# A transformer block on one core: the transfers of the keys are issued from ScalarE's queue instead of the sync engine's

## The chip, the core and the metric

The kernel runs on 1 core of one Trainium2 chip. The metric is device microseconds of one execution. Before the change three runs took 1652.53 to 1654.51 us, median 1653.11.

## What is computed

Per batch element (16 of them, each 512 positions by 128 channels): x plus half of a spiking feed-forward layer, plus attention, plus half of the same feed-forward layer again.

```python
x = x + 0.5 * ffn(layernorm(x), W_fc, W_proj)
x = x + attn(layernorm(x), w_qkv, w_out, b_out)   # 16 heads of 64, causal, ALiBi slopes
x = x + 0.5 * ffn(layernorm(x), W_fc, W_proj)
# attn: q, k, v = split(x @ w_qkv); softmax(q*SCALE @ k.T - slope*|i-j|, causal) @ v; @ w_out + b_out
# ffn:  y = relu(x @ W_fc.T)**2 @ W_proj.T; 5 steps of mem = 0.9*mem + y - (mem > 1); mean of (mem > 1)
```

## The kernel before

A **block** is one batch element (b, 16 of them). Its 16 heads are worked in 8 **pairs** (p). A pair has one **slot** (s) in which TensorE makes its scores, and a slot has 6 **beats** (k). The steady state is about 99 us per block. Per beat each engine works off a fixed list written out by hand: TensorE makes one tile of scores (`scores`, L394 and L395), transposes probabilities of the pair before (L408), multiplies probabilities with values of the pair before that (L423), and does a piece of side work (table `SIDE`, L58): the projections of q, k and v, both feed-forward layers and the output. VectorE adds the ALiBi bias and takes the row maximum (`bias_max`, L610). ScalarE makes the exponentials (`exps`, L874, each followed by a read of the accumulator) and copies out of PSUM (L885, L892, L902, L908). GpSimd normalises (L1012). The order of ScalarE's parts within a beat is "STAE": side copies, turned tiles, attention copy, exponentials.

Each float32 operand of the scores is a high part and a low part. Queries and keys of pair p+1 are projected in slot p. ScalarE copies the high part (L902), VectorE subtracts for the low part (L727 for q, L734 for k). Each result holds two heads, one in partitions 0 to 63 (top) and one in 64 to 127 (low), and the scores want high and low parts of ONE head stacked over the 128 partitions. Six transfers per pair from SBUF to SBUF do that. All are issued by the sync engine, in the function `place`:

- `low_queries`: waits for the low part of q, then 2 transfers (L311), 256 KB each; semaphore `s_twice[par][1]`.
- `low_keys`: waits for the high part of k, 1 transfer (L316), waits for the low part, 1 transfer (L318), 128 KB each; semaphore `s_keys[par][1]`.
- `top_queries`: waits until both transfers of `low_queries` have landed, then 1 transfer of 256 KB (L322); `s_twice[par][0]`.
- `top_keys`: waits until both of `low_keys` have landed, then 1 transfer of 128 KB (L327); `s_keys[par][0]`.

The order is low, low, top, top, with queries ahead of keys where `q_first(p)` says that q is projected first. A wait in this list holds back all that comes after it. TensorE waits for both "[1]" semaphores ahead of beat 0 of the pair's slot (head 1) and for both "[0]" semaphores ahead of beat 2 (head 0):

```python
                elif i == NT - 1:
                    pe.wait_ge(s_twice[p % 2][first], twice_no(b, p, first))
                    pe.wait_ge(s_keys[p % 2][first], keys_no(b, p, first))
```

The beats in which k is projected are 1, 1, 3, 2, 0, 1, 0, 2 for slots 0 to 7 (table `SIDE`).

Of the kernel before, what the change touches and what calls it, by code (L numbers as in the profile page):

```python
# [7 lines left out]
F32 = mybir.dt.float32  # L8
F32R = mybir.dt.float32r

P = 128
B, N, C = 16, 512, 128
HEADS, DH = 16, 64
# [3 lines left out]
PAIRS = HEADS // 2  # L17
# [9 lines left out]
BEATS = len(TILES)  # L27
# [20 lines left out]
def place_of(h, j):  # L48
# [9 lines left out]
SIDE = [  # L58
    (0, 1, "k", 0, 0), (0, 1, "q", 0, 0), (0, 4, "v", 0, 0), (0, 4, "t1", 0, 1), (0, 5, "v", 1, 0),
    (1, 0, "fc1", 0, 1), (1, 1, "k", 0, 0), (1, 2, "q", 0, 0), (1, 4, "fc1", 1, 1), (1, 4, "fc1", 2, 1),  # L60
    (1, 5, "out", 0, -1),
# [19 lines left out]
def macaron_kernel(nc: bass.Bass, x, w_qkv, w_out, b_out, w_fc, w_proj, out):  # L81
    ctx = ExitStack()
    with ctx:
# [50 lines left out]
        keys = sb("keys", [P, 2, 2, N], F32R)  # L134
        k_lo = sb("k_lo", [P, N], F32R)
# [11 lines left out]
        def weights_twice(kind, low, h):  # L147
# [9 lines left out]
        s_keys = [[sem(f"s_keys_{n}{h}") for h in range(2)] for n in ("even", "odd")]  # L157
# [9 lines left out]
        s_q, s_qhi, s_qlo, s_k, s_khi, s_klo, s_v, s_vals = (  # L167
            sem(n) for n in ("s_q", "s_qhi", "s_qlo", "s_k", "s_khi", "s_klo", "s_v", "s_vals"))
# [26 lines left out]
        def qk_no(b, p):  # L195

            return b * PAIRS + p
# [5 lines left out]
        def keys_no(b, p, h):  # L203

            return (b * (PAIRS // 2) + (p + 1) // 2) * (16, 32)[h]
# [63 lines left out]
                slot(B - 1, s, (B - 1) % 2, (-1, 0))  # L269
            tail()  # L270

        def q_first(p):

            return [kind for s, _, kind, _, _ in SIDE if s == (p - 1) % PAIRS and kind in "qk"] == ["q", "k"]

        def side_at(s, k, offsets):

# [8 lines left out]
        def _(sp):  # L286
# [13 lines left out]
            def place(b, p):  # L300

                top, low = slice(0, DH), slice(DH, P)
                par = p % 2
                def low_queries():
                    sp.wait_ge(s_qlo, qk_no(b, p))
                    for rows in (top, low):  # L310
                        sp.dma_start(queries[rows, par, 1, :, :].bitcast(F32),  # L311
                                     queries[low, par, 0, :, :].bitcast(F32)).then_inc(s_twice[par][1], 16)

                def low_keys():
                    sp.wait_ge(s_khi, qk_no(b, p))
                    sp.dma_start(keys[top, par, 1, :].bitcast(F32), keys[low, par, 0, :].bitcast(F32)).then_inc(s_keys[par][1], 16)  # L316
                    sp.wait_ge(s_klo, qk_no(b, p))
                    sp.dma_start(keys[low, par, 1, :].bitcast(F32), k_lo[low, :].bitcast(F32)).then_inc(s_keys[par][1], 16)  # L318

                def top_queries():  # L320
                    sp.wait_ge(s_twice[par][1], twice_no(b, p, 1))
                    sp.dma_start(queries[low, par, 0, :, :].bitcast(F32),  # L322
                                 queries[top, par, 0, :, :].bitcast(F32)).then_inc(s_twice[par][0], 16)

                def top_keys():
                    sp.wait_ge(s_keys[par][1], keys_no(b, p, 1))
                    sp.dma_start(keys[low, par, 0, :].bitcast(F32), k_lo[top, :].bitcast(F32)).then_inc(s_keys[par][0], 16)  # L327

                if q_first(p):
                    low_queries()  # L330
                    low_keys()
                    top_queries()
                    top_keys()
                else:
                    low_keys()
                    low_queries()
                    top_keys()
                    top_queries()

            def slots(b, par, last):  # L340

# [521 lines left out]
        def _(act):  # L863
# [30 lines left out]
            def high_half(n, kind, i, b, s, par):  # L894
# [33 lines left out]
                elif kind in ("y1", "y3"):  # L928
# [6 lines left out]
                        wait(act, s_x1, b + 3 if not isinstance(b, int) else min(b + 3, B))  # L935
                    act.copy(ysb[:, i * 2 * C:(i + 1) * 2 * C], src[:, 0:2 * C]).then_inc(s_ysb[w], 1)

            def slot(b, s, par, offsets):
                for k in range(BEATS):
                    for part in ACTORDER[s][k]:  # L940
                        if part == "S":
                            for n, kind, i, off, ss in side_at(s, k - 1, offsets):
                                high_half(n, kind, i, b + off, ss, (par + off) % 2)
                        elif part == "T":
                            for t in range(len(TRUNS)):
                                if TBEAT[s][t] == k and exists(*before(b, s, 1)):
                                    turned_out(*before(b, s, 1), t)
                        elif part == "A" and k == ATTBEAT[s] and exists(*before(b, s, 2)):
                            att_out(*before(b, s, 2), par if s >= 2 else 1 - par)
                        elif part == "E" and exists(b, s):  # L950
                            exps(b, s, k)
# [143 lines left out]
```

## Time and profile before

| | |
|---|---|
| median of 3 runs | 1653.11 us |
| the profiled execution | 1654.96 us, of which the span of instructions is 1653.2 us |
| TensorE (PE) busy | 96% of the span |
| TensorE weight loads (PEld) | 78% |
| ScalarE (ACT) | 78% |
| VectorE (DVE) | 71% |
| GpSimd (POOL) | 57% |
| mean granted TensorE clock | 0.989 |
| transfers queries<-queries | 381 issues, 256 KB each |
| transfers keys<-k_lo | 254 issues, 128 KB each |
| transfers keys<-keys | 127 issues, 128 KB each |

Busy shares tell which engine has room; they don't tell which wait ends last. The issue of a DMA isn't counted as busy. "SPq" is the sync engine's queue, "ACTq" ScalarE's sequencer. A wait put down to "issue" is one for which the profile shows no releaser; a landing of a DMA can be behind it. Matmul ends are modelled.

### The profile page before, as it was taken

Reading aid. Unit: us, or ns where it says so; the run is one execution under the profiler, and the core shown is the slowest. Engines: PE = TensorE matmul, PEld = TensorE weight load, DVE = VectorE, ACT = ScalarE, POOL = GpSimd, SP = SyncE. Lnnn points to the kernel's source line nnn. Section 1 sums busy time; section 2 is a strip of 40 time slices with the busy share of each in tenths; the row PEclk is TensorE's granted clock in tenths of the full one; section 3 lists DMA queues with packets and bytes.
Section 4 is the critical chain, followed back from the end, with each engine's and each line's share of the span. In section 5 each row is a group of like instructions: output and inputs, shape, how many; then the busy total and the mean of one; then the engine's idle time right before and its main releaser. Section 6 shows DMA issues by size and latency. Waiting matters only on the chain.

```text
span 1653.2 us, 34904 instructions
## 1 busy us (share of the span) xinstructions
PE 1584.1 (96%) x10922; PEld 1295.4 (78%) x10922; DVE 1180.7 (71%) x4264; ACT 1294.3 (78%) x3468; POOL 947.8 (57%) x1252
## 2 busy tenths in 40 slices
PE   6899999999999999999999999999999999999996
PEld 5777878788787887878788787887878788787775
DVE  5575785858769586785848769586785858778564
ACT  5688887878878787887878878788887878878782
POOL 2555565656656566565656656566565656656460
PEclk7999999999999999999999999999999999999998
DMA  2454544444545444544444545444544444545430
GB/s 85 86 116 93 114 102 96 100 106 93 122 87 117 90 95 100 116 104 94 102 101 95 122 87 112 91 99 100 116 104 93 104 102 96 113 88 114 96 84 14
DMA packets 80054, 163.17 MB, mean 99 GB/s; under 512 B 12800, under 2 KB 30848, under 8 KB 79744
## 3 DMA queue, kind: packets, MB, share of 16 engines
q1 hardware_dynamic: 79872, 160.94, 44.9%
q8 instruction: 90, 1.47, 0.4%
q14 instruction: 92, 0.75, 0.1%
HBM read 6.88 MB, written 4.19 MB: 7 GB/s over the span
## 4 chain that ended last, share of the span: by engine, by line
PE 78%; DVE 11%; DMA 4%; issue 4%; ACT 1%; SPq 1%; POOL 0%; DVEq 0%; POOLq 0%; ACTq 0%
PE bank L423 13%; PE bank L408 13%; PE bank L394 8%; PE bank L395 8%; PE bank L374 7%; PE bank L468 7%; PE bank L476 6%; PE bank L375 6%; PE bank L378 6%; DMA queries<-queries 4%; DVE negsc L610 2%; DVE drive L670 2%; DVE spikes L667 1%; DVE queries L727 1%; DVE negmem L673 1%
## 5 line engine op out<-in xcount | busy, mean ns | idle before, releaser
L1012 POOL TENSOR_TENSOR prob<-prob,rsum 128x512 f32<-128x512 f32 (+3 forms) x1024 | 761.7, 760 | 633.9 <-DVE rsum L619 632.9
L874 ACT ACTIVATE prob<-negsc,negmax 128x512 f32<-128x512 f32 (+3 forms) x1024 | 575.6, 565 | 108.7 <-DVE negmax L610 103.4
L610 DVE CUSTOM_DVE_ANT_0 negsc<-bank,alibi 128x512 f32<-128x512 f32 (+3 forms) x1024 | 466.4, 474 | 1.0 <-PE bank L395 0.6
L885 ACT COPY probT<-bank 128x512 f32<-128x512 f32 x640 | 362.0, 587 | 63.5 <-PE bank L408 63.5
L394 PE MATMUL bank<-keys,queries 128*128 128x256 f32 (+2 forms) x1024 | 346.7, 350 | 31.3 <-issue 26.1
L619 DVE RECIPROCAL rsum<-sums 128x1 f32<-128x1 f32 (+1 forms) x768 | 121.4, 158 | 353.1 <-PE bank L395 335.7
L408 PE MATMUL bank<-ident,prob 128*128 128x128 f32 x2560 | 364.4, 273 | 1.3 <-POOL prob L1012 1.3
L408 PEld LDWEIGHTS bank<-ident,prob 128*128 128x128 f32 x2560 | 301.0, 140 | 26.1 <-POOL prob L1012 4.8
L395 PE MATMUL bank<-keys,queries 128*128 128x256 f32 (+2 forms) x1024 | 318.6, 325 | 0.0
L423 PE MATMUL bank<-probT,vals 128*64 128x512 f32 (+3 forms) x2048 | 303.9, 439 | 0.7 <-ACT probT L885 0.7
L423 PEld LDWEIGHTS bank<-probT,vals 128*64 128x64 f32 x2048 | 135.5, 136 | 159.7 <-issue 135.4
L394 PEld LDWEIGHTS bank<-keys,queries 128*128 128x128 f32 x1024 | 194.0, 189 | 58.0 <-issue 35.9
L395 PEld LDWEIGHTS bank<-keys,queries 128*128 128x128 f32 x1024 | 194.7, 190 | 13.1
L874 ACT ACTIVATION_READ_ACCUMULATOR prob<-negsc,negmax 128x1 f32 x1024 | 199.0, 194 | 0.0
L892 ACT COPY attT<-bank 128x512 f32<-128x512 f32 x128 | 75.1, 587 | 92.3 <-PE bank L423 92.2
L1018 POOL TENSOR_TENSOR hid<-hid 128x512 f32<-128x512 f32 x120 | 129.9, 1093 | 4.0 <-ACT hid L927 3.8
L468 PE MATMUL bank<-wproj,hid 128*128 128x128 f32 x1024 | 127.5, 278 | 0.7 <-ACT hid L927 0.7
L468 PEld LDWEIGHTS bank<-wproj,hid 128*128 128x128 f32 x1024 | 119.1, 192 | 6.8 <-issue 3.0
L476 PE MATMUL bank<-wo,attT 128*128 128x128 f32 x960 | 117.0, 275 | 0.0
L476 PEld LDWEIGHTS bank<-wo,attT 128*128 128x128 f32 x960 | 113.0, 192 | 1.4 <-issue 0.2
L667 DVE SCALAR_TENSOR_TENSOR spikes<-negmem,spikes 128x512 f32<-128x512 f32 (+1 forms) x136 | 113.1, 834 | 1.2
L734 DVE TENSOR_TENSOR k_lo<-bank,keys 128x512 fp32r<-128x512 f32 x127 | 86.5, 681 | 18.5 <-ACT keys L902 17.8
(102 smaller groups left out, 2221.8 us busy)
## 6 DMA issues: line engine op xcount, KB each, us to landing
queries<-queries SPq DMA_DIRECT2D x381, 256.0 KB, 2.9
keys<-k_lo SPq DMA_DIRECT2D x254, 128.0 KB, 2.7
keys<-keys SPq DMA_DIRECT2D x127, 128.0 KB, 2.3
x_in<-in_L_attn_x_dram SPq DMA_DIRECT2D x16, 256.0 KB, 3.1
out_dram<-x SPq DMA_DIRECT2D x15, 256.0 KB, 2.4
prob<-in_L_attn_w_qkv_dram SPq DMA_DIRECT2D x1, 1536.0 KB, 9.3
wo<-in_L_attn_w_out_dram SPq DMA_DIRECT2D x1, 512.0 KB, 10.3
probT<-in_L_ffn_W_fc_dram SPq DMA_DIRECT2D x1, 256.0 KB, 3.4
```

Of the source, the lines that this page charges most:

```text
L394: pe.matmul(dst, q_hi[:, p % 2, h, rows], keys[:, p % 2, h, 0:width], start=True, stop=False)
L395: mm = pe.matmul(dst, q_lo[:, p % 2, h, rows], keys[:, p % 2, h, 0:width], start=False, stop=True)
L408: mm = pe.transpose(turn_bank[n % 2][:, col:col + P], prob[:, p % 2, h, PCOL[i] + j * P:PCOL[i] + (j + 1) * P], ident[:, :])
L423: mm = pe.matmul(pv_bank[h * DH:(h + 1) * DH, j * P:N], vals[:, (p // 2) % 2, j, (p % 2) * P + h * DH:(p % 2) * P + (h + 1) * DH], probT[: ...
L468: mm = pe.matmul(dst[:, t * C:(t + 1) * C], hid[:, i, rows], wproj[:, i, :], start=(i == 0 and t == 0), stop=(i == FC - 1), skip_group_che ...
L476: mm = pe.matmul(dst[:, 0:C], attT[:, att_at(m, par), t * P:(t + 1) * P], wo[:, m, :], start=(m == 0), stop=(m == PAIRS - 1))
L610: ins = dve.tensor_tensor_reduce(negsc[:, k % 3, col:col + WIDTH[i]], src, alibi[:, 2 * p + h, N - WIDTH[i]:N], 1.0, MASKED, ALU.add, ALU.min,
L667: ins = dve.scalar_tensor_tensor(out=spikes[:, cols], in0=mem[:, cols], scalar=sign * THRESHOLD, in1=spikes[:, cols], op0=fires, op1=ALU.add)
L874: ins = act.activation(prob[:, p % 2, h, PCOL[i]:PCOL[i] + WIDTH[i]], negsc[:, k % 3, col:col + WIDTH[i]], ACT.Exp, bias=negmax[:, p % 2, ...
L885: act.copy(probT[:, turn_slot(p, t), :], turn_bank[(len(TRUNS) * p + t) % 2][:, :]).then_inc(s_turned_out, 1)
L1012: ins = pool.tensor_tensor(pr, pr, rsum[:, p % 2, seg:seg + 1].to_broadcast([P, WIDTH[i]]), ALU.mult)
L1018: pool.tensor_tensor(hid[:, i, :], hid[:, i, :], hid[:, i, :], ALU.mult).then_inc(s_hid[w], 1)
```

## The change

The functions `low_keys` and `top_keys` leave the sync engine's program, which keeps `low_queries` and `top_queries`, in that order for every pair. ScalarE's program gets the two functions with the same waits and the same three transfers, and a dispatcher `transfers` that is called at the start of each beat, ahead of all of ScalarE's own parts. With K the beat in which k is projected (`KEYBEAT`), it calls `low_keys` at the start of beat K+2 and `top_keys` at the start of beat K+4; beats from 6 on are beats of the next slot.

```diff
--- before
+++ after
@@ -269,9 +269,7 @@
                 slot(B - 1, s, (B - 1) % 2, (-1, 0))
             tail()
 
-        def q_first(p):
-
-            return [kind for s, _, kind, _, _ in SIDE if s == (p - 1) % PAIRS and kind in "qk"] == ["q", "k"]
+        KEYBEAT = [[k for s, k, kind, _, _ in SIDE if s == slot and kind == "k"][0] for slot in range(PAIRS)]
 
         def side_at(s, k, offsets):
 
@@ -311,31 +309,13 @@
                         sp.dma_start(queries[rows, par, 1, :, :].bitcast(F32),
                                      queries[low, par, 0, :, :].bitcast(F32)).then_inc(s_twice[par][1], 16)
 
-                def low_keys():
-                    sp.wait_ge(s_khi, qk_no(b, p))
-                    sp.dma_start(keys[top, par, 1, :].bitcast(F32), keys[low, par, 0, :].bitcast(F32)).then_inc(s_keys[par][1], 16)
-                    sp.wait_ge(s_klo, qk_no(b, p))
-                    sp.dma_start(keys[low, par, 1, :].bitcast(F32), k_lo[low, :].bitcast(F32)).then_inc(s_keys[par][1], 16)
-
                 def top_queries():
                     sp.wait_ge(s_twice[par][1], twice_no(b, p, 1))
                     sp.dma_start(queries[low, par, 0, :, :].bitcast(F32),
                                  queries[top, par, 0, :, :].bitcast(F32)).then_inc(s_twice[par][0], 16)
 
-                def top_keys():
-                    sp.wait_ge(s_keys[par][1], keys_no(b, p, 1))
-                    sp.dma_start(keys[low, par, 0, :].bitcast(F32), k_lo[top, :].bitcast(F32)).then_inc(s_keys[par][0], 16)
-
-                if q_first(p):
-                    low_queries()
-                    low_keys()
-                    top_queries()
-                    top_keys()
-                else:
-                    low_keys()
-                    low_queries()
-                    top_keys()
-                    top_queries()
+                low_queries()
+                top_queries()
 
             def slots(b, par, last):
 
@@ -935,8 +915,30 @@
                         wait(act, s_x1, b + 3 if not isinstance(b, int) else min(b + 3, B))
                     act.copy(ysb[:, i * 2 * C:(i + 1) * 2 * C], src[:, 0:2 * C]).then_inc(s_ysb[w], 1)
 
+            def low_keys(b, p):
+                par, top, low = p % 2, slice(0, DH), slice(DH, P)
+                act.wait_ge(s_khi, qk_no(b, p))
+                act.dma_start(keys[top, par, 1, :].bitcast(F32), keys[low, par, 0, :].bitcast(F32)).then_inc(s_keys[par][1], 16)
+                act.wait_ge(s_klo, qk_no(b, p))
+                act.dma_start(keys[low, par, 1, :].bitcast(F32), k_lo[low, :].bitcast(F32)).then_inc(s_keys[par][1], 16)
+
+            def top_keys(b, p):
+                par, top, low = p % 2, slice(0, DH), slice(DH, P)
+                act.wait_ge(s_keys[par][1], keys_no(b, p, 1))
+                act.dma_start(keys[low, par, 0, :].bitcast(F32), k_lo[top, :].bitcast(F32)).then_inc(s_keys[par][0], 16)
+
+            def transfers(b, s, k):
+                for made, after, send in ((s, 2, low_keys), (s, 4, top_keys), (s - 1, 2, low_keys), (s - 1, 4, top_keys)):
+                    at = KEYBEAT[made % PAIRS] + after + (BEATS if made == s - 1 else 0) - (2 * BEATS if made == s - 1 else 0)
+                    if at == k:
+                        of = (b, made) if made >= 0 else (b - 1, PAIRS - 1)
+                        nxt = (of[0], of[1] + 1) if of[1] < PAIRS - 1 else (of[0] + 1, 0)
+                        if of[0] >= 0 and nxt[0] < B:
+                            send(*nxt)
+
             def slot(b, s, par, offsets):
                 for k in range(BEATS):
+                    transfers(b, s, k)
                     for part in ACTORDER[s][k]:
                         if part == "S":
                             for n, kind, i, off, ss in side_at(s, k - 1, offsets):
```

So the two calls stand at these places of ScalarE's program (slot, beat): for pair 1 (0,3) and (0,5); pair 2 (1,3) and (1,5); pair 3 (2,5) and (3,1); pair 4 (3,4) and (4,0); pair 5 (4,2) and (4,4); pair 6 (5,3) and (5,5); pair 7 (6,2) and (6,4); pair 0 of the next block (7,4) and (0,0).

## Rows read from the trace of the kernel before

**Rows 1.** The page, part 1: busy us (share of the span) and instructions of each engine.

```profile
PE 1584.1 (96%) x10922; PEld 1295.4 (78%) x10922; DVE 1180.7 (71%) x4264; ACT 1294.3 (78%) x3468; POOL 947.8 (57%) x1252
```

**Rows 2.** Waits, longest first: us in total, times, longest us.

```profile
PE bank L394 <- issue: 26.1, 18, 2.3
...
PE bank L394 <- DMA queries<-queries: 4.4, 5, 2.2
```

**Rows 3.** Timeline around one block's end: start us, us, instruction, [idle before <-releaser].

```profile
720.79 1.10 SPq L311 DMA_DIRECT2D queries<-queries  x2
...
721.94 0.61 SPq L316 DMA_DIRECT2D keys<-keys  x1
...
722.60 1.25 SPq L318 DMA_DIRECT2D keys<-k_lo  x1
...
723.59 1.03 PE L408 MATMUL bank<-ident,prob 128*128 128x128 f32 x8
...
725.03 0.46 SPq L322 DMA_DIRECT2D queries<-queries  x1
...
726.30 0.46 SPq L327 DMA_DIRECT2D keys<-k_lo  x1
...
726.37 0.47 PE L394 MATMUL bank<-keys,queries 128*128 128x512 f32 x1 [1.75 <-issue]
...
729.10 0.40 PE L394 MATMUL bank<-keys,queries 128*128 128x512 f32 x1
```

**Rows 4.** Busy us by stretch, then granted clock, DMA share, GB/s.

```profile
core 0: us, PE busy (x) PEld busy (x) DVE busy (x) ACT busy (x) POOL busy (x), PEclk, DMA share, GB/s
722.00:725.50 3.50, 2.62 (x24) 1.89 (x20) 3.50 (x14) 2.72 (x9) 1.99 (x3) 1.00 0.97 196
700.00:800.00 100.00, 98.25 (x690) 80.79 (x688) 74.31 (x270) 81.04 (x220) 59.53 (x78) 1.00 0.47 102
```

**Rows 5.** L322, one transfer of 256 KB: issue in ns, us to landing.

```profile
L322 SPq DMA_DIRECT2D queries<-queries x1: 462/462/462, 725.0 to 725.0; - x1
...
DMA to landing us min/median/max: 2.8/2.8/2.8
```

**Rows 6.** L327, one transfer of 128 KB: issue in ns, us to landing.

```profile
L327 SPq DMA_DIRECT2D keys<-k_lo x1: 461/461/461, 777.0 to 777.0; - x1
...
DMA to landing us min/median/max: 2.2/2.2/2.2
```

**Rows 7.** Timeline of slot 3 into slot 4, same block.

```profile
774.79 0.46 SPq L318 DMA_DIRECT2D keys<-k_lo  x1
...
776.10 0.59 ACT L892 COPY attT<-bank 128x512 f32<-128x512 f32 x1 [0.98 <-PE bank L423]
...
777.03 0.46 SPq L327 DMA_DIRECT2D keys<-k_lo  x1
...
778.07 0.48 PE L394 MATMUL bank<-keys,queries 128*128 128x512 f32 x1
...
779.00 0.07 DVE L610 DVE_READ_ACCUMULATOR2_ANT negmax<- 128x1 f32 x1
...
779.10 0.40 ACT L874 ACTIVATE prob<-negsc,negmax 128x128 f32<-128x128 f32 x1
...
779.80 0.19 ACT L874 ACTIVATION_READ_ACCUMULATOR prob<-negsc,negmax 128x1 f32 x1
...
780.69 0.48 PE L394 MATMUL bank<-keys,queries 128*128 128x512 f32 x1
```

**Rows 8.** A wait instruction in ScalarE's sequencer ahead of slot 4: ns, when.

```profile
L183 ACTq EVENT_SEMAPHORE  x1: 17/17/17, 779.1 to 779.1; - x1
```

**Rows 9.** Timeline of slot 3, beats 0 to 2, same block.

```profile
768.33 0.08 DVE L610 DVE_READ_ACCUMULATOR2_ANT negmax<- 128x1 f32 x1
...
769.08 0.19 ACT L874 ACTIVATION_READ_ACCUMULATOR prob<-negsc,negmax 128x1 f32 x1
...
770.62 0.48 PE L394 MATMUL bank<-keys,queries 128*128 128x512 f32 x1
```

## The prediction

> **What bounds the kernel now.** I read the page's busy times first, then the waits, then the timeline at the places the waits point to. TensorE is busy for 96% of the span, ScalarE for 78% [rows 1]; in a steady stretch of 100 us TensorE has 98.25 and ScalarE 81.04 [rows 4]. So the kernel is bound by TensorE's own work, and the end moves only by what makes TensorE wait, or stop waiting. Its largest wait is 26.1 us in 18 waits ahead of the scores (L394), and 4.4 us more are put down to the queries' transfers [rows 2]. The timeline shows where: once per block, at the turn from slot 7 to slot 0, TensorE ends its transposes near 724.62 and starts the scores at 726.37, after 1.75 us idle [rows 3]. This repeats at each of the 15 turns between blocks, so it is worth some 15 x 1.75 = 26 us. The row names "issue" as the cause, but the sync engine tells what ended it: it issues the top keys at 726.30, and it does that when the low keys have landed. TensorE started 0.07 us later on the same semaphore. The low queries had landed by 725.03, when the top queries went out. So what ends last there is the low part of the keys: the transfer issued at 722.60, behind two of queries and one of keys.
>
> At the other slots the landings come ahead of TensorE, as the short sum of all waits on L394 says. The change moves issue times, so these margins have to be looked at.
>
> **Which times move.** The new program has three things to price: when each transfer is issued, what the issue costs ScalarE, and how the transfers share the DMA engines.
>
> **When ScalarE issues.** A DMA instruction is handled by the sequencer. Does it wait until the engine has finished the instructions before it? Rows of this trace bear on that. Ahead of slot 4's first exponential ScalarE's program has a wait instruction of the sequencer, already satisfied. It ran at 779.1 [rows 8], while the engine still had the four instructions of beat 5 ahead of it, the last ending at 779.80 + 0.19 = 779.99. What happened at 779.07 was that VectorE delivered the last bias of beat 5 (779.00 + 0.07), which those four instructions wait for [rows 7]. So the sequencer passes an instruction on as soon as its semaphore is there, not when the engine is done. I take it that a DMA issue does the same, and goes out when the last semaphore before it has come.
>
> The Trainium skill says as much (Perfetto Trace Analysis, "DVE / Act Engine Instruction"): instructions go into a wait queue and an execution FIFO and the sequencer moves on. By that page the sum would be the same or a little better for ScalarE.
>
> **Low keys.** They wait for ScalarE's copy of the high part and VectorE's low part in both programs. For seven of the eight pairs these come last, or nearly, so the issue stays where it is, give or take a few tenths: no change. Pair 3 (called at beat 5) also waits for the attention copy of beat 4 in the same queue, which is about when the sync engine gets to it too.
>
> **Top keys.** They used to go out as the low keys landed. Now they also stand behind ScalarE's beat K+3. Take pair 4, called at (4,0). Today the issue is at 777.03. After, not before 779.07 + 0.03 = 779.1, two us later. A transfer of 128 KB takes 2.2 us from issue to landing [rows 6], so it lands at 781.35 at the earliest. TensorE starts the scores that need it at 780.69, without idle time [rows 7]. That is a new stall of 0.65 us, where there were 1.4 us of margin, in each of 16 blocks: 16 x 0.65 = 10.4 us. Pair 3, called at (3,1): the exponential of (3,0) waits for a bias that ends at 768.33 + 0.08 = 768.41; issue 768.45, landing 770.65 to 770.7, TensorE 770.62 [rows 9]: 0.05 us, 16 x 0.05 = 0.8 us. For the top keys of pair 0 the low keys land last today (issue 726.30) and TensorE wants them at 729.10, so landing at 728.5 leaves 0.6 us [rows 3]; unchanged. For the other five pairs the low keys land last in both programs, or the projection is two beats and more earlier relative to the slot that needs it; I cost them at nothing, and what it costs if that is wrong for one of them is the shape of pair 4 again, up to 0.65 us per block.
>
> **The stall at the block's turn.** Do the keys come sooner now that they don't queue behind the queries? All four low transfers together are 2 x 256 + 2 x 128 = 768 KB. From 722.0 to 725.5 the DMA engines are busy for 0.97 of the time and move 196 GB/s [rows 4]; 768 KB at that rate take 4.0 us, which is nearly the whole time from the first data to the last landing. TensorE needs all of it ahead of beat 0. The order in which it is moved doesn't change when the last piece lands. I cost this at nothing: neither gain nor loss.
>
> The order can delay the queries, though. If the two queues share the engines, the low queries land at up to 726.3 instead of 725.03, the top queries go out up to 1.27 us later, and need 2.8 us [rows 5]: 729.1, and up to 729.7 if the top keys' 128 KB (2.8 - 2.2 = 0.6 us, [rows 5, 6]) get in between. TensorE wants them at 729.10: 0 to 0.6 us per turn. I take 0.2, nearer the lower end because the keys start more than 1 us after the queries: 15 x 0.2 = 3 us. One queue alone can't show this, so it is a bound, not a reading.
>
> The Trainium skill has a rule for it (DMA: Bandwidth & Descriptors, "Queues, rings and completion order"): each DMA engine goes round the queues that have work, a packet at a time. By that rule the upper half of the 0 to 0.6 us would be right, and the sum some 3 to 5 us higher.
>
> **What the issue costs ScalarE.** Three issues of 0.46 us per slot [rows 6, 7] are 1.4 us, 11 us per block, against 19% idle, some 19 us per block [rows 4]. While the sequencer issues, the engine works off what it was passed before. Where the sequencer has to wait for the low part of k it runs dry: for pair 4 it is free again at 774.79 + 0.46 = 775.25, and ScalarE is some 0.7 us late; but in that beat it waits 0.98 us for TensorE anyway, up to 776.10 [rows 7]. That idle time is the cover; without it the 0.7 us would reach VectorE's and GpSimd's work and then the transposes. Lower bound nothing. Upper bound: some issues take 1.25 us when three others are in flight, as at 722.60 [rows 3]; if that happened on ScalarE in two slots without cover it would be 2 x 0.8 = 1.6 us per block, 25 us. The nearest row is that of a queue with few transfers in flight (0.46), which ScalarE's will be, so I take 1 us in all.
>
> **What the sync engine gains.** Its queue no longer holds a queries transfer behind a wait for keys. In slot 3 the top queries now wait for the low part of k. Without L318 ahead of them (774.79 to 775.25) they go out up to 0.5 us sooner and share the engines with pair 4's low keys, which then land up to 0.6 us later than 777.03, at 777.6, still ahead of 778.07 [rows 6, 7]. No gain, as TensorE waits for queries almost nowhere (4.4 us in all, [rows 2]).
>
> **The sum.** 10.4 + 0.8 + 3 + 1 = 15 us. On the profiled execution, 1654.96 us with a span of 1653.2, this gives 1670. The median of the runs is 1653.11, 1.85 us less, so the forecast is 1668 us. A measurement of this kernel can tell some 0.2% (3.3 us) from no change.
>
> **Rivals.**
>
> (1) **Forecast: late top keys.** 1661 to 1690: the lower end is pair 4 with a landing a little quicker, the upper one the full sharing (9 us) and part of the 25 us on ScalarE. Chance 0.60.
>
> (2) **Issues in line with the engine.** If a DMA goes out only after the instructions ahead of it have executed, pair 4's top keys go at 779.99 and land at 782.2, a stall of 1.5 us; pair 3's at 769.27, landing 771.5, 0.85 us [rows 7, 9]; pair 0's top keys come some 0.4 us too late. That is 2.75 x 15.7 = 43 us. On top come issue times that find no idle time, and waits of ScalarE for low keys that land after beat K+4 has begun; at 0 to 2 us per block 0 to 31 us. Time 1696 to 1728. Against it speaks the wait instruction that ran ahead [rows 8]; for it, that no DMA on ScalarE is in this trace. Chance 0.13.
>
> (3) **Two queues are faster than one.** If the engines move more when both queues feed them, the stall of 1.75 us shrinks. At most all 26 us go, less pair 4's 10.4: 1637; half of it gives 1650. For it: today's rate is 196 GB/s, and nothing in the trace says that this is a ceiling. Against: the DMA engines are already busy for 0.97 of that stretch. Chance 0.12.
>
> The Trainium skill speaks against (3) (same DMA page, "Issuing engines are not separate DMA queues"): all queues run on the same 16 engines, and a second issuer saves only issue time.
>
> (4) **No difference.** Pair 4's stall comes true only in part, or a small gain at the turn pays for it: within 3.3 us of 1653. It would also be so if TensorE could make up pair 4's wait at the next turn between blocks; I see no way, since the chain that ends there starts from TensorE's own projections in slot 7. Chance 0.15.
>
> **Chances and range.** Faster by over 0.2%: 0.12, from (3). Within 0.2%: 0.15, from (4). Slower: 0.60 + 0.13 = 0.73. The range of 1650 to 1705 takes in (1), (4), the mild half of (3), and the start of (2); some 0.2 lie outside.
>
> **What would show it.** Right: the three key transfers in ScalarE's sequencer; L327's counterpart for pair 4 issued about when the last bias of slot 3 ends, and a new idle time of some 0.65 us on TensorE ahead of the scores of beat 2 in slot 4, 16 times; the stall at the block's turn still near 1.75 us. Wrong by (2): the transfer starts at the end of the last exponential, ScalarE's idle time before L874 and L885 is mostly gone, and VectorE's and GpSimd's waits for it grow. Wrong by (3): DMA rate above 196 GB/s at the turn and an idle time there well under 1.75 us. Wrong by (4): the new idle time is there and the 1.75 us are smaller by as much.

## The result, and the profile after

The changed kernel takes 1675.66 us (median of 4 runs, 1674.57 to 1677.72), the kernel before 1652.82 in the runs beside them: ratio 1.0139, 95% interval 1.0124 to 1.0154. The profiled execution has a span of 1673.5 us, 20.3 more than before; the mean granted clock is 0.993 against 0.989, so the clock is not the cause. The lines of TensorE's, VectorE's and ScalarE's programs are 20 lower than before (GpSimd's 2 higher): L394 is L374, L408 is L388, L610 is L590, L874 is L854, L885 is L865.

The page and the list of waits:

```profile
PE 1593.1 (95%) x10922; PEld 1293.0 (77%) x10922; DVE 1178.7 (70%) x4264; ACT 1297.5 (78%) x3468; POOL 946.7 (57%) x1252
```

```profile
PE bank L374 <- issue: 25.7, 35, 1.7
...
PE bank L374 <- DMA queries<-queries: 7.1, 8, 2.2
```

TensorE waits ahead of the scores 35 times instead of 18 [rows 2], but the sum is 25.7 us instead of 26.1. So most of the new time isn't under that name. I therefore compared the start of the scores' matmuls in both traces, beat by beat, and summed, for each place (slot, beat), what it adds to the shift, over the 15 blocks that end with a turn. The differences add up to 21.5 us; ahead of the first block 3.2 us are gained, in the last block 2.3 lost, and 21.5 - 3.2 + 2.3 = 20.6 is the difference of the spans but for 0.3. (8,0) is the first beat of the next block. Worked out from the two traces:

```
place (slot,beat)                     us in 15 blocks   the prediction's term
(4,2) and (4,0), pair 4               9.4 + 1.6 = 11.0   10.4
(3,2), pair 3                         3.9                0.8
(1,0) to (1,2), (4,5) to (7,2)        3.0 + 4.8 = 7.8    1   (cost on ScalarE)
(8,0), the turn                       -0.9               3
the other places, gains and losses    -0.3
```

**Pair 4.** Timeline of slot 3 into slot 4, one block (start us, us, engine line, instruction, [idle before <-releaser]):

```profile
782.58 0.46 SPq L314 DMA_DIRECT2D queries<-queries  x1
...
782.82 0.47 ACTq L923 DMA_DIRECT2D keys<-k_lo  x1
...
786.22 0.47 PE L374 MATMUL bank<-keys,queries 128*128 128x512 f32 x1
...
787.01 0.07 DVE L590 DVE_READ_ACCUMULATOR2_ANT negmax<- 128x1 f32 x1
...
787.13 0.47 ACTq L928 DMA_DIRECT2D keys<-k_lo  x1
...
787.81 0.19 ACT L854 ACTIVATION_READ_ACCUMULATOR prob<-negsc,negmax 128x1 f32 x1
...
789.46 0.47 PE L374 MATMUL bank<-keys,queries 128*128 128x512 f32 x1 [0.40 <-issue]
```

The bias ends at 787.01 + 0.07 = 787.08, the top keys go out at 787.13, and ScalarE's engine works on the instructions ahead of them until 787.81 + 0.19 = 788.00. So the sequencer ran ahead of the engine by 0.87 us. TensorE starts at 789.46, 2.33 us after the issue, with 0.40 us idle before it. The average shift at this place is 9.4 / 15 = 0.63: nothing in the first block, 0.51 to 0.90 in the other 14. Ends of matmuls are modelled, so the starts, which the table uses, are the better measure. Another row matters here: the low keys went out at 782.82, 0.24 us behind the top queries at 782.58, which the kernel before had issued after them. Its row, 0.51 us behind the low keys of 774.79 [rows 7]:

```profile
775.30 0.59 SPq L322 DMA_DIRECT2D queries<-queries  x1
```

Counted from the scores of (4,0), the top queries went out 778.07 - 775.30 = 2.77 us ahead before, and 786.22 - 782.58 = 3.64 after, 0.87 sooner. In the list of the sync engine they had stood behind the low keys' issue and behind the wait for the low part of k; both are gone. The low keys are overtaken like this in 10 of the 15 blocks. The two transfers by themselves (issue in ns, when; us to landing):

```profile
L314 SPq DMA_DIRECT2D queries<-queries x1: 461/461/461, 782.6 to 782.6; - x1
...
DMA to landing us min/median/max: 3.1/3.1/3.1
```

```profile
L923 ACTq DMA_DIRECT2D keys<-k_lo x1: 469/469/469, 782.8 to 782.8; - x1
...
DMA to landing us min/median/max: 3.3/3.3/3.3
```

The low keys take 3.3 us; before, the top keys followed them after 777.03 - 774.79 = 2.24 [rows 7].

**The block's turn.** Timeline, the counterpart of [rows 3]:

```profile
728.61 1.10 SPq L309 DMA_DIRECT2D queries<-queries  x2
...
729.75 0.47 ACTq L921 DMA_DIRECT2D keys<-keys  x1
...
730.35 1.29 ACTq L923 DMA_DIRECT2D keys<-k_lo  x1
...
731.73 0.58 ACT L865 COPY probT<-bank 128x512 f32<-128x512 f32 x1 [1.28 <-PE bank L403]
...
732.46 0.63 PE L388 MATMUL bank<-ident,prob 128*128 128x128 f32 x4 [0.43 <-ACT probT L865]
...
732.83 0.46 SPq L314 DMA_DIRECT2D queries<-queries  x1
...
734.21 0.47 ACTq L928 DMA_DIRECT2D keys<-k_lo  x1
...
734.28 0.47 PE L374 MATMUL bank<-keys,queries 128*128 128x512 f32 x1 [1.18 <-issue]
```

Busy us by stretch, then clock, share of the DMA engines, GB/s:

```profile
729.50:733.00 3.50, 3.07 (x26) 2.05 (x22) 3.50 (x16) 1.98 (x5) 1.99 (x3) 1.00 0.93 190
```

TensorE waits 1.18 us and starts 0.07 after the issue of the top keys, as before: the low keys land last. The four low transfers have two queues now and the rate is 190 GB/s with the engines busy for 0.93, against 196 and 0.97 [rows 4]. Nothing is moved faster. The top queries go out at 732.83, 4.22 after the low ones; before it was 725.03 - 720.79 = 4.24 [rows 3]. The queries are not delayed. The issue of the second keys transfer took 1.29 us on ScalarE's queue, and the copy L865 behind it starts as it ends (730.35 + 1.29 = 731.64, 731.73). TensorE waits 0.43 us for that copy at 732.46. With the 1.18 this makes 1.61 in place of 1.75: a wait taken out of the same stall.

**ScalarE waits for landings.** `top_keys` waits until both low keys have landed. In one block (timeline, slot 0 into slot 1, pair 1's keys), and in the waits of the whole trace:

```profile
337.74 1.23 ACTq L923 DMA_DIRECT2D keys<-k_lo  x1
...
342.54 0.47 ACTq L928 DMA_DIRECT2D keys<-k_lo  x1
343.10 0.59 ACT L888 COPY vals<-bank 128x512 f32<-128x512 f32 x1 [0.98 <-DMA keys<-k_lo]
...
343.74 0.39 PE L354 MATMUL bank<-wv_hi,xa_hi 128*128 128x256 f32 x1 [1.05 <-ACT vals L888]
```

```profile
ACT xf_hi L897 <- DMA keys<-k_lo: 5.7, 4, 1.8
PE bank L388 <- ACT probT L865: 5.3, 14, 0.5
...
PE bank L354 <- ACT vals L888: 3.8, 4, 1.4
...
ACT vals L888 <- DMA keys<-k_lo: 2.3, 2, 1.3
...
ACT hid L907 <- DMA keys<-k_lo: 1.9, 3, 0.8
```

The low keys were issued at 337.74 and the top keys, which wait for them, at 342.54, 4.8 us later. Behind that wait stood the copy of values (0.98 idle), and TensorE waited 1.05 us for it. By these rows ScalarE stands 9.9 us in nine places where low keys haven't landed. Behind each of the nine TensorE shifts by 0.2 to 1.4 us, in the same block and at most five beats on: 2.5 us at (1,0) in two blocks, 2.8 at (4,5) and (5,3) in four, 1.1 at (6,2) in three, 6.4 in all. This is most of the third line of the table, but not all: 2.2 us come at (1,2) in two blocks where ScalarE stands at no landing. There TensorE waits for top queries, which the sync engine issues as before, and which took 4.5 and 4.3 us to land:

```profile
145.50 0.50 PE L374 MATMUL bank<-keys,queries 128*128 128x512 f32 x1 [0.75 <-DMA queries<-queries]
```

The first block gains 1.4 us at (1,0) and (1,1) against these losses. The same view of L923, the second transfer of low keys, over the whole trace:

```profile
L923 ACTq DMA_DIRECT2D keys<-k_lo x127: 467/469/2143, 42.6 to 1611.5; - x127
...
DMA to landing us min/median/max: 2.2/3.3/5.1
```

Most of its issues take 0.47 us, some up to 2.14, and it lands after 2.2 to 5.1 us (2.2 to 4.9 in the kernel before). A queue that only issues can bear that; in ScalarE's queue a late landing holds the copies for TensorE.

### The profile page after: what moved, and what is told of

The parts are those of the page before. It is cut to its first block, busy times and chain, and to the rows that moved or that the text cites. A ratio compares the mean times of both kernels' runs of the same rounds, so it can differ in the third digit from the quotient of the medians.

```text
span 1673.5 us, 34904 instructions
## 1 busy us (share of the span) xinstructions
PE 1593.1 (95%) x10922; PEld 1293.0 (77%) x10922; DVE 1178.7 (70%) x4264; ACT 1297.5 (78%) x3468; POOL 946.7 (57%) x1252
## 4 chain that ended last, share of the span: by engine, by line
PE 68%; DVE 13%; issue 6%; DMA 5%; ACT 5%; ACTq 1%; POOL 1%; SPq 0%; DVEq 0%; POOLq 0%
PE bank L403 12%; PE bank L388 11%; PE bank L374 8%; PE bank L375 7%; PE bank L448 7%; PE bank L354 6%; PE bank L456 6%; PE bank L355 5%; PE bank L358 5%; DMA queries<-queries 3%; DVE drive L650 2%; DVE negsc L590 2%; DMA keys<-k_lo 2%; ACT prob L854 2%; DVE negmem L653 2%
## 5 line engine op out<-in xcount | busy, mean ns | idle before, releaser
L854 ACT ACTIVATE prob<-negsc,negmax 128x512 f32<-128x512 f32 (+3 forms) x1024 | 576.0, 566 | 105.3 <-DVE negmax L590 95.9
L590 DVE CUSTOM_DVE_ANT_0 negsc<-bank,alibi 128x512 f32<-128x512 f32 (+3 forms) x1024 | 466.3, 474 | 0.8 <-issue 0.5
L865 ACT COPY probT<-bank 128x512 f32<-128x512 f32 x640 | 363.5, 590 | 101.8 <-PE bank L388 68.9
L374 PE MATMUL bank<-keys,queries 128*128 128x256 f32 (+2 forms) x1024 | 346.6, 350 | 33.0 <-issue 25.7
L388 PE MATMUL bank<-ident,prob 128*128 128x128 f32 x2560 | 366.9, 273 | 7.0 <-ACT probT L865 5.3
L388 PEld LDWEIGHTS bank<-ident,prob 128*128 128x128 f32 x2560 | 300.6, 140 | 35.1 <-issue 8.4
L374 PEld LDWEIGHTS bank<-keys,queries 128*128 128x128 f32 x1024 | 193.3, 189 | 68.2 <-issue 40.1
L854 ACT ACTIVATION_READ_ACCUMULATOR prob<-negsc,negmax 128x1 f32 x1024 | 200.9, 196 | 0.0
L714 DVE TENSOR_TENSOR k_lo<-bank,keys 128x512 fp32r<-128x512 f32 x127 | 86.4, 680 | 20.0 <-ACT keys L882 18.4
## 6 DMA issues: line engine op xcount, KB each, us to landing
wo<-in_L_attn_w_out_dram SPq DMA_DIRECT2D x1, 512.0 KB, 10.4
```

The costliest lines, as they stand in the source:

```text
L374: pe.matmul(dst, q_hi[:, p % 2, h, rows], keys[:, p % 2, h, 0:width], start=True, stop=False)
L388: mm = pe.transpose(turn_bank[n % 2][:, col:col + P], prob[:, p % 2, h, PCOL[i] + j * P:PCOL[i] + (j + 1) * P], ident[:, :])
L590: ins = dve.tensor_tensor_reduce(negsc[:, k % 3, col:col + WIDTH[i]], src, alibi[:, 2 * p + h, N - WIDTH[i]:N], 1.0, MASKED, ALU.add, ALU.min,
L854: ins = act.activation(prob[:, p % 2, h, PCOL[i]:PCOL[i] + WIDTH[i]], negsc[:, k % 3, col:col + WIDTH[i]], ACT.Exp, bias=negmax[:, p % 2, ...
L865: act.copy(probT[:, turn_slot(p, t), :], turn_bank[(len(TRUNS) * p + t) % 2][:, :]).then_inc(s_turned_out, 1)
```

## Experiments

My theory, as the result left it: pair 4's top keys are late (11 us), the rest is ScalarE standing at waits for landings and the sharing of the DMA engines. One rival: the issues themselves cost ScalarE time. Another: the turn's stall, untouched, is where a gain could have come from (rival (3) of the prediction). Every kernel computes the same. Shifts at a place are against the trace of before, over 15 blocks, worked out as above; each ratio is to the kernel before, with its 95% interval. Line numbers differ a little from kernel to kernel; the names of the tiles tell which instruction it is.

### Which step holds the loss of pair 4: one beat earlier, one beat later

```diff
+        TOPSHIFT = {3: -1}
...
+                    after += TOPSHIFT.get(made % PAIRS, 0) if send is top_keys else 0
```

`TOPSHIFT` names the slot in which a pair is made, and pair 4 is made in slot 3. Earlier:

> The changed kernel, but the top keys of pair 4 are issued one beat earlier in ScalarE's program, at the start of (3,5) instead of (4,0). Theory (late top keys): the new idle time of TensorE ahead of the scores of slot 4, beat 2 goes away, 0.6 to 0.7 us in each of 16 blocks, so 10 us less than the changed kernel's 1675.7: about 1665, ratio to before 1.0075. Rival A (each issue on ScalarE costs ScalarE time, wherever it stands): as many issues as before, so no gain, 1675, ratio 1.014. Rival B (two queues share the DMA engines and every landing is later): no gain either, 1675.

Later, with `{3: 1}`:

> The changed kernel, but the top keys of pair 4 are issued one beat later, at the start of (4,1). Theory (late top keys): the issue moves by the time between the last bias of (3,5) and that of (4,0), 0.65 us on VectorE, and TensorE's idle time ahead of slot 4, beat 2 grows by as much in each of 16 blocks: 10 us more, 1686, ratio 1.020. Rivals A and B: no change, 1675.

Later gave 1685.37 us, 1.0199 (1.0180 to 1.0219): as expected. The shift at (4,2) grew from 9.4 to 20.5 us. Waits of this kernel:

```profile
PE bank L376 <- issue: 38.3, 37, 1.7
```

The place of the call in ScalarE's program sets that stall. Earlier gave 1673.96 us, 1.0125 (1.0106 to 1.0145): far less gain than expected. The 9.4 us at (4,2) fell to 1.3, yet (4,4) lost 7.9, some 0.87 us in each of nine blocks. Waits and timeline of the earlier one:

```profile
ACT vals L890 <- DMA keys<-k_lo: 11.5, 11, 1.2
```

```profile
581.92 0.46 SPq L316 DMA_DIRECT2D queries<-queries  x1
...
582.15 0.47 ACTq L925 DMA_DIRECT2D keys<-k_lo  x1
...
585.51 0.47 ACTq L930 DMA_DIRECT2D keys<-k_lo  x1
...
586.08 0.59 ACT L890 COPY vals<-bank 128x512 f32<-128x512 f32 x1 [1.06 <-DMA keys<-k_lo]
```

The top keys were called earlier, but their wait was for a landing: low keys issued at 582.15, landed by 585.51, 3.36 us later, where the kernel before has 2.24. Until then ScalarE's queue stood, and ScalarE had been idle for 1.06 us when its copy of values began. In the five blocks in which the low keys went out ahead of the top queries and landed in time, nothing above 0.03 us is left at (4,0), (4,2) and (4,4). (The 1.3 at (4,2) is nearly all from one block, where the top keys took 3.8 us to land.)

### Low keys and top keys apart

Top keys back on the sync engine's queue, low keys on ScalarE's:

```diff
-                low_queries()
-                top_queries()
+                if q_first(p):
+                    low_queries()
+                    top_queries()
+                    top_keys()
+                else:
+                    low_queries()
+                    top_keys()
+                    top_queries()
...
-                for made, after, send in ((s, 2, low_keys), (s, 4, top_keys), (s - 1, 2, low_keys), (s - 1, 4, top_keys)):
+                for made, after, send in ((s, 2, low_keys), (s - 1, 2, low_keys)):
```

> Two of the three key transfers (low keys) on ScalarE's queue, the third (top keys) back on the sync engine's queue, in its old place. Theory (late top keys): pair 4's and pair 3's late landings are gone, as are ScalarE's waits for a landing; what is left is pair 4's low keys landing later beside its top queries (0.2 us per block) : 1653 + 3 to 5 = 1656 to 1658, ratio 1.002 to 1.003. Rival A (cost per issue on ScalarE): two thirds of the 23 us stay: 1668, ratio 1.009. Rival B (sharing by two queues): most of it stays, 1668 or more.

The opposite, with `low_keys()` in the sync engine's list (before `top_queries`) and only `top_keys` in ScalarE's loop:

> The complement: low keys on the sync engine's queue in their old place, top keys on ScalarE's queue at the changed kernel's places. Theory (late top keys): pair 4 (0.65 us) and pair 3 (0.15 us) stay late in every block, 13 us, and ScalarE still stands still where the low keys have not landed at beat K+4, some 4 us: 1667 to 1671, ratio 1.009 to 1.011. Rival A (cost per issue): one third of the 23 us, 1660, ratio 1.005.

Top keys back: 1660.14 us, 1.0036 (1.0024 to 1.0049). That is a little above the 1.002 to 1.003 expected. Low keys back: 1671.54 us, 1.0105 (1.0089 to 1.0122), as expected, with 11.3 us at (4,2) and 4.0 at (3,2). It also has 4.4 us at (0,2), mostly in three blocks, a place that the prediction had at nothing: in one of them pair 0's top keys, issued at 230.27, landed after 4.25 us, while the block's result was stored and the next input loaded. The two losses, 5.6 and 17.0 us, add up to nearly the 22.8 of the changed kernel. So the transfer that waits for a landing makes most of the loss. What the first kernel has left is mostly at (4,0), 4.9 us:

```profile
778.92 0.46 SPq L318 DMA_DIRECT2D queries<-queries  x1
...
779.05 0.47 ACTq L937 DMA_DIRECT2D keys<-k_lo  x1
...
783.28 0.46 SPq L323 DMA_DIRECT2D keys<-k_lo  x1
...
783.36 0.47 PE L388 MATMUL bank<-keys,queries 128*128 128x512 f32 x1 [0.79 <-issue]
```

The top queries go out 0.13 us ahead of the low keys, which land 4.23 us after their issue; TensorE waits 0.79 for them. This is the worst of 12 such blocks: two have landings of 4.1 and 4.2 us and make 1.9 of the 4.9, the other ten have 3.4 to 3.6.

### Holding the queries back

The kernel before had pair 4's low keys ahead of its top queries since one queue held both. Two ways to give pair 4 that order back, by the sync engine:

```diff
                 def top_queries():
+                    if p == 4:
+                        sp.wait_ge(s_klo, qk_no(b, p))
```

and the same with another semaphore:

```diff
                 def top_queries():
+                    if p == 4:
+                        sp.wait_ge(s_keys[par][1], keys_no(b, p, 1))
```

The first form waits until the low part is made, the second until the low keys have landed. First form, on the two kernels above (top keys earlier; top keys on the sync engine's queue):

> The run with pair 4's top keys one beat earlier, and in addition the sync engine waits for the low part of k before it issues pair 4's top queries, as it did before the change. Theory (landing waits on ScalarE): in that run the stall of slot 4, beat 2 was gone in all blocks, but in about half of them (8 or 9 of 15) TensorE lost 0.87 us at slot 4, beat 4 instead; in those the top queries had been issued ahead of the low part of k, the low keys landed 1.1 us later and ScalarE stood at its wait for them. With the hold these 7.9 us and 1.6 us at slot 4, beat 0 go: 1674.0 - 9.5 = 1664 to 1666, ratio 1.007. Rival (the loss at beat 4 is the cost of an issue in a full beat of ScalarE): no change, 1674, ratio 1.0125.

> The run with the top keys back on the sync engine's queue, and in addition the same hold of pair 4's top queries. Theory (sharing of the DMA engines): what that run still lost against the kernel before, 4.9 us at slot 4, beat 0, is the low keys landing behind top queries that were issued ahead of them. With the hold it goes: 1654 to 1656, ratio 0.999 to 1.001. Rival (it is what the issues of the low keys cost ScalarE): no change, ratio 1.0036.

They gave 1675.23 us, 1.0119 (1.0102 to 1.0135), and 1659.67 us, 1.0033 (1.0021 to 1.0046): no gain clear of the intervals, against expectation. The timeline of the first tells why:

```profile
586.67 0.46 SPq L318 DMA_DIRECT2D queries<-queries  x1
586.67 0.49 ACTq L927 DMA_DIRECT2D keys<-k_lo  x1
...
590.25 0.47 ACTq L932 DMA_DIRECT2D keys<-k_lo  x1
...
590.81 0.59 ACT L892 COPY vals<-bank 128x512 f32<-128x512 f32 x1 [1.27 <-DMA keys<-k_lo]
```

Both queues were waiting for the same semaphore and issued at the same moment, 586.67. The low keys' landing took 590.25 - 586.67 = 3.58 us, against 3.36 without the hold. To wait for the same event doesn't order two queues.

Second form:

> Low keys on ScalarE's queue, top keys on the sync engine's, and pair 4's top queries held until the low keys have landed. Theory (sharing): the 5 us at (4,0) that both runs without such a hold lost go, and nothing else is left: ratio 0.999 to 1.001. Rival (cost of the low keys' issues on ScalarE): ratio 1.0035 as before.

> Pair 4's top keys one beat earlier on ScalarE's queue, and the sync engine issues pair 4's top queries only after the low keys have landed. The hold tried before let both go at the same moment (586.67 on both queues), and the low keys landed 3.56 us after issue instead of 2.2. Theory (two queues share the engines, and ScalarE stands at its wait for the landing): held until the landing, the low keys land after 2.2 us again, ScalarE's wait is short and the 7.9 us at (4,4) and 4 us at (4,0) go: 1675 - 11 = 1662 to 1666, ratio 1.005 to 1.007. Rival (an issue in this beat costs ScalarE too much by itself): no change, 1.012.

With the top keys on the sync engine's queue: 1654.27 us, 1.0005 (0.9993 to 1.0017). The loss at (4,0) is gone, with the low keys of every pair still issued by ScalarE. This settles both disputed costs: sharing with the top queries was the 4.9 us, and two of the three issues per pair cost ScalarE nothing that reaches the end, within the interval, whose upper end is 2.8 us. The rival of costly issues falls for these two. The hold has a small price of its own: 2.3 us at (4,2), in four blocks in which the top queries or top keys, now issued later, landed after TensorE wanted them.

With all keys on ScalarE, pair 4's top keys earlier: 1669.84 us (1660.72 to 1675.03), 1.0088 (1.0062 to 1.0114), a little above the 1.005 to 1.007 expected. (4,0) and (4,4) are clean, but in three blocks of the profiled execution (1673.62 us, one of the longer ones) 3.8 us a block come at (4,5) and (5,0) together:

```profile
1089.73 1.24 ACTq L927 DMA_DIRECT2D keys<-k_lo  x1
...
1094.53 0.47 ACTq L932 DMA_DIRECT2D keys<-k_lo  x1
1095.09 0.59 ACT L901 CAST xf_hi<-bank 128x512 fp32r<-128x512 f32 x1 [2.13 <-DMA keys<-k_lo]
...
1096.46 0.50 PE L358 MATMUL bank<-xf_hi,wfc_hi 128*128 128x512 f32 x1 [1.91 <-DVE xf_lo L723]
```

This is pair 5's wait for its low keys, 4.80 us after their issue: ScalarE stood for 2.13 us, TensorE for 1.91. The same shape as pair 4's, at the next pair.

### All pairs placed by hand

```diff
+        TOPSHIFT = {2: -1, 3: -1, 0: 1, 4: 1}
```

That is: the top keys of pairs 3 and 4 one beat earlier, those of pairs 1 and 5 one later. With the first form of the hold, and with the second:

> All three key transfers on ScalarE's queue, with the beats of the top keys fitted: pairs 3 and 4 one beat earlier, pairs 1 and 5 one beat later, and the hold of pair 4's top queries. Theory: every known cause of the 23 us is gone, (3,2) 3.9 us, (4,0) and (4,2) 11 us, ScalarE's waits for landings 5 us: 1655 to 1658, ratio 1.000 to 1.003. Rival A (issues on ScalarE cost time wherever they stand): 1668 or more.

> All three key transfers on ScalarE's queue, top keys of pairs 3 and 4 one beat earlier, of pairs 1 and 5 one beat later, pair 4's top queries held until the low keys have landed. Theory: as for the two others, and the waits of pairs 1, 3 and 5 are gone too: 1656 to 1660, ratio 1.001 to 1.004. If ratio stays above 1.008 a cost of issuing from ScalarE is left that I haven't named.

1677.22 us, 1.0137 (1.0124 to 1.0150), and 1661.16 us, 1.0043 (1.0029 to 1.0058). Both miss what was expected, the second by little. The first is again the hold that doesn't hold (4.6 us at (4,0), 10.5 at (4,4)); the difference of the two, 16 us, is what the order of two transfers of one pair is worth in this kernel. The second is the best with all keys on ScalarE and still slower than before: it keeps 7.5 us in 15 blocks, 6.0 of them in small pieces at (0,2), (1,2), (1,3), (6,2) and (7,2), whose causes weren't tested. No version ran faster than the kernel before.

### What the turn's stall is worth

The kernel before, with the projections of q and k in slot 7 moved up, and two of v ahead of them, so that slot 7's keys and queries are made a beat sooner:

```diff
-    (6, 5, "v", 0, 0),
-    (7, 0, "v", 1, 0), (7, 1, "q", 0, 1), (7, 2, "k", 0, 1),
+    (6, 4, "v", 0, 0), (6, 5, "v", 1, 0),
+    (7, 0, "q", 0, 1), (7, 1, "k", 0, 1),
```

> The kernel before (all transfers on the sync engine), with four entries of the table SIDE moved by hand: the projections of q and k in slot 7 one beat earlier (beats 0 and 1), the two projections of v that stood at (6,5) and (7,0) at (6,4) and (6,5). It tests what the stall at the block's turn is made of. Theory (the last of 768 KB lands too late, however queued): the transfers start a beat, 1.6 us or more, earlier and the idle time of 1.75 us at each of 15 turns shrinks to 0.2 us or less: 1654 - 23 = 1630, range 1627 to 1640, ratio 0.986. Rival (TensorE's wait there is set by something other than the transfers): within 3 us of 1654.

1658.5 us, 1.0032 (1.0020 to 1.0044): slower, not 0.986, a little outside the 3 us of the rival too. Its waits and timeline:

```profile
PE bank L408 <- POOL prob L1012: 18.4, 29, 1.1
```

```profile
822.44 2.37 POOL L1012 TENSOR_TENSOR prob<-prob,rsum 128x512 f32<-128x512 f32 x2 [1.30 <-DVE rsum L619]
822.68 0.47 PE L394 MATMUL bank<-keys,queries 128*128 128x512 f32 x1
...
824.87 0.66 PE L408 MATMUL bank<-ident,prob 128*128 128x128 f32 x4 [1.13 <-POOL prob L1012]
```

The idle time ahead of (0,0), 25.3 us in 15 turns before, fell to 1.7, and TensorE starts the scores at once (822.68 has no idle). But two microseconds later it waits 1.13 us for GpSimd's normalised probabilities (822.44 + 2.37 = 824.81), and a little later again. That wait came to 18.4 us where it had been 1.3. By place: 18.9 us are gained at (8,0), and 14.9 + 5.2 + 3.7 = 23.8 lost at (0,2), (0,3) and (1,0) just behind it.

Was GpSimd late all along, or did the moved work make it late? The same two rows of the kernel before, at the turn of [rows 3]:

```profile
723.85 2.37 POOL L1012 TENSOR_TENSOR prob<-prob,rsum 128x512 f32<-128x512 f32 x2 [1.51 <-DVE rsum L619]
...
727.27 0.60 PE L408 MATMUL bank<-ident,prob 128*128 128x128 f32 x4
```

GpSimd ends at 723.85 + 2.37 = 726.22. Without the stall of 1.75 us TensorE would want it at 727.27 - 1.75 = 725.52, 0.70 us sooner. So part of it was there, hidden by the stall on keys, and part came with the edit: from the scores of (7,3) on (719.33 before, 816.98 here) GpSimd takes 6.89 us to that end before and 7.83 here. An estimate from the trace of before is that the stall was worth at most 1.75 - 0.70 = 1.05 us per turn, some 16 us and not 26, if all else stayed; no run got any of it. Whether another order of the work could is open.

## Why the prediction was right, and where it wasn't

The time came out 7.7 us above the forecast of 1668, within the range, and slower as forecast. The largest term was right for its reason; that the sum came this near is partly luck, as errors both ways were in it.

**When ScalarE issues: right.** 787.13 in the row above is 0.05 us behind the bias's end and 0.87 ahead of the engine's. Rival (2) falls with it. What the Trainium skill states of the sequencer moving on (Perfetto Trace Analysis, "DVE / Act Engine Instruction") agrees with this row.

**Pair 4's top keys: right in place, kind and size.** 10.4 us forecast for 16 blocks, 9.4 at (4,2) in 15; one beat later adds 11.1 to it. The stall was forecast 16 times and came 14 times: the first and the last block don't have it.

**Pair 4's low keys "still ahead of 778.07", at no cost: the step that failed on its own terms.** I had seen that the top queries would lose the transfer ahead of them, and put it at "up to 0.5 us sooner": I took off the issue of L318, and not the wait for the low part of k ahead of it in the same list. They went out 0.87 us sooner, which is ahead of the low keys and not behind them. The sharing I had priced at 0.6 us on a margin of 1.04. The runs show landings 1.0 to 1.4 us later in most overtaken blocks (3.2 to 3.6 us in place of 2.24) and 1.6 to 2.0 later in a few. On TensorE it cost 1.6 us here, 4.9 in the kernel with the top keys back, and 7.9 by way of ScalarE's queue in the one with them earlier. The 1.6 and the 4.9 differ by how far ahead the queries go: 0.15 to 0.56 us in 10 blocks here, 0 to 0.16 in 12 blocks there. Leaving out the two blocks with over 4 us, low keys land 0.4 to 0.6 us after the top queries in both, so the closer the two issues are, the longer the low keys take. Why the distance differs stays open.

**ScalarE's cost: mis-sized, 1 us forecast, about 7.8 measured at the places of that line of the table, and by another cause.** I looked at how long an issue takes, and argued that ScalarE's queue would have few transfers in flight and so issue in 0.46. Both were wrong: L923 takes up to 2.14 us, 1.29 at the turn. But the low keys alone cost nothing (1.0005). What costs is `top_keys`: a wait for a landing that came up to 4.8 us after the issue, with copies for TensorE behind it. The prediction counted the issues of the moved step and left out its wait, except for rival (2). The nine places above make 6.4 us of it, read from the trace; in the kernel with the top keys back ScalarE stands at no landing of keys. The 2.2 us at (1,2) are late top queries, and what made those late was not tested.

**Pair 3: mis-sized.** 0.05 us per block forecast, 0.14 measured in a typical one, and 1.6 in the first.

**The turn: right on the stall, nothing for the queries' delay.** 1.61 us idle against 1.75, and no later top queries: 3 us forecast, -0.9 measured at (8,0), and -0.4 at (0,2), where TensorE needs them. The 3.2 us gained ahead of the first block need not come from the change: the kernel with all transfers on the sync engine and the projections moved has 3.6 there, and the others have 0.2 to 4.1. What makes them differ stays open.

**Rival (3): wrong in kind and price.** 190 GB/s on two queues against 196 on one. By the Trainium skill (DMA: Bandwidth & Descriptors, "Issuing engines are not separate DMA queues") a second issuer only saves issue time, and this agrees. And "at most all 26 us go" was far too high a bound: by the rows of the kernel before GpSimd leaves some 16 of them, and the edit that took the stall away lost 0.3%.

The sum hid two errors against each other: the turn and the head came out 7.1 us better than forecast (3.9 and 3.2), ScalarE, pair 3, pair 4's low keys and the last block worse.

## What to carry to other kernels

Moving a DMA to a compute engine's queue moves its waits too. Here the issues whose semaphores come early cost nothing measurable (1.0005), while the one that waits for another transfer's landing (2.2 to 5.1 us) held the copies behind it whenever the landing came late. And a single queue is also an order: list which transfers overtake which once it is split, and where the order matters let the less urgent one wait until the urgent one has landed; waiting for the event that releases both did not order them here (both issued at 586.67). When a call is taken out of a list, take its waits out of the estimate too, and not only its issue time. Before a stall is counted as a possible gain, look which engine is late just behind it.

## What the runs showed that I had not expected

- An issue of 1.23 to 1.29 us (337.74, 730.35, 1089.73) on a queue that had only one earlier transfer of its own to work on. So the slow issue at [rows 3] need not be a matter of three transfers ahead of it in the same queue.
- 128 KB of keys issued 0.24 us behind 256 KB of queries on the other queue landed after 3.3 us instead of 2.2, while the queries took 3.1 us, where the same transfer took 3.0 before (775.30) and that of [rows 5] 2.8. Nearly all of the delay fell on the smaller transfer. The Trainium skill says that each DMA engine goes round its queues packet by packet (DMA: Bandwidth & Descriptors, "Queues, rings and completion order"). That both are slowed agrees; in these rows they are slowed unevenly.
